# Four graph layers: 64-row tiles instead of zero-padded operands, rows loaded a step ahead, work moved between engines

## The edit

- Scores and the products with V of both attention layers, and the third layer's product of `A` and `Wh`, run as matmuls of 32 or 64 rows that use different row and column tiles of the array. The zero-padded tiles and their initial memsets are gone.
- The queue that loads `x` rows runs one step ahead of the other engines.
- First layer: all of the keys are copied by ScalarE (half of them were by VectorE). The keys' projection shares bank 0 with the transposed rows, and the low part of the transposed rows is made at the next step. Scores take four banks; the transpose of the rows stands between those of the two scaled probability tiles.
- Third layer: `Wh` is computed in units of 512, 512, 256, 260, 256 and 260 columns instead of 320, 384 and 324 twice; `hp` uses one bank for each sample of a pair; `ha` lies in two banks and is handed on half by half.
- Fourth layer: the ReLU goes into the scaling by `factor`, the addition of the residual goes from VectorE to GpSimd, and the second exponential comes after the copies of q and k.

The core of the diff:

```diff
-def run_steps(eng, step, groups, lag):
+def run_steps(eng, step, groups, lag, ahead=0):
     head = (lag + 3) // 2 * 2
-    body = (groups - head) // 2 * 2
+    body = (groups - head - ahead) // 2 * 2
...
-        k_bd = sb("k_bd", [P, 2, KC, NB, HPC, S], F32, MOVED)
-        v_bd = sb("v_bd", [P, 2, PAIRS, 2, HH, 2, VW], F32, HELD if direct else MOVED)
-        shifted = sb("shifted", [P, 2, NT, TP * heads, S])
-        prob = sb("prob", [P, 2, NT, TP * heads, S])
-        smax = sb("smax", [P, 2, NT, TP * heads])
-        probT = sb("probT", [P, 2, NT, TP * HH, P], F32, MOVED if direct else HELD)
-        rz = sb("rz", [P, 2, NT, TP * heads])
+        k = sb("k", [P, 2, KC, TOK], F32, MOVED)
+        v = sb("v", [P, 2, PAIRS, 2, HPC, VW], F32, HELD if direct else MOVED)
...
-        B_Q, B_K, B_V, B_PROJ = 1, 2, 1, 3
-        B_S, B_O = 4, 6
-        B_PT = [4, 5] if NT == 2 else [5]
+        B_Q, B_K, B_V, B_PROJ = 1, 0 if direct else 2, 1, 3
+        B_S, B_O = 2 if direct else 4, 6
+        B_PT = [4, 5] if direct else [5]
...
-                gn = ln.group(g)
-                if g.reg is None and g.c == EarlyLoads.FIRST:
+                gn = ln.group(g.back(-1))
...
-            run_steps(sp, step, groups, 3)
+            run_steps(sp, step, groups, 3, ahead=2)
...
+                def evacuate_T(dst, bank, n):
+                    if bq is None:
+                        return nc.scalar.activation(dst[:, b1.slot], ps[:, bank, :].rearrange("p (c t) -> p c t", c=KC), ACT.Copy)
+                    for c in range(KC):
+                        last = nc.scalar.activation(dst[:, b1.slot, c], ps[:, bank, c * TOK:(c + 1) * TOK],
+                                                    ACT.Identity, bias=b_col[:, n, c:c + 1], scale=1.0)
+                    return last
+                if not direct and c2.exists(groups):
                     exponential(0)
                 if b1.exists(groups):
                     after(act, q_in_psum, b1)
                     after(act, scores_in_psum, b1.back(2))
-                    if bq is not None:
-                        for c in range(KC):
-                            last = nc.scalar.activation(q[:, b1.slot, c], ps[:, B_Q, c * TOK:(c + 1) * TOK],
-                                                        ACT.Identity, bias=b_col[:, 0, c:c + 1], scale=1.0)
-                    else:
-                        last = nc.scalar.activation(q[:, b1.slot], ps[:, B_Q, :].rearrange("p (c t) -> p c t", c=KC),
-                                                    ACT.Copy)
-                    last.then_inc(q_ready.sem, 1)
-                if NT == 2 and c2.exists(groups):
+                    evacuate_T(q, B_Q, 0).then_inc(q_ready.sem, 1)
+                if direct and c2.exists(groups):
+                    exponential(0)
+                if b1.exists(groups):
+                    after(act, k_in_psum, b1)
+                    evacuate_T(k, B_K, 1).then_inc(k_ready.sem, 1)
...
+                    prev = ln.group(g.back(1))
                     if gn is not None:
                         ln.statistics(dve, gn, first=True)
+                    if prev is not None:
+                        after(dve, v_in_psum, prev.back(2))
+                        ln.evacuate_lo(dve, prev, B_HT)
...
-                    after(dve, k_in_psum, b1)
-                    after(dve, scores_in_psum, b1.back(2))
-                    for hp in range(HPC // 2, HPC):
-                        r0 = hp * HD
-                        src = ps[r0:r0 + HD, B_K, :].rearrange("p (c b t) -> p c b t", c=KC, b=NB)
-                        dst = k_bd[r0:r0 + HD, b1.slot, :, :, hp, :]
-                        for c in range(KC):
-                            if bk is not None:
-                                last = nc.vector.tensor_scalar(dst[:, c], src[:, c], b_col[r0:r0 + HD, 1, c:c + 1], None, ALU.add)
-                            else:
-                                last = nc.vector.tensor_copy(dst[:, c], src[:, c])
-                    last.then_inc(k_bd_dve_ready.sem, 1)
...
+                    after(pe, k_ready, c2)
+                    after(pe, probT_ready, c2.back(1))
+                    if direct:
+                        after(pe, y_ready, c2.back(2))
+                    for hp in range(HPC):
+                        mask_bank(hp)
+                    for p in range(PAIRS):
+                        for c in range(KC):
+                            col = (p * KC + c) * S
                             for b in range(2):
-                                pb = (t * TP + pl) * 2 + b
-                                for c in range(KC):
-                                    col = pl * heads * S + c * HPC * S
-                                    last = nc.tensor.matmul(
-                                        ps[b * S:(b + 1) * S, B_S + t, col:col + HPC * S],
-                                        q[:, u, c, pb * S:(pb + 1) * S], k_bd[:, u, c, pb],
-                                        start=False, stop=True, skip_group_check=True)
-                        last.then_inc(scores_in_psum.sem, 1)
+                                toks = slice((2 * p + b) * S, (2 * p + b + 1) * S)
+                                for hp in range(HPC):
+                                    r = slice(hp * HD, (hp + 1) * HD)
+                                    last = nc.tensor.matmul(ps[b * S:(b + 1) * S, B_S + hp, col:col + S],
+                                                            q[r, u, c, toks], k[r, u, c, toks],
+                                                            start=False, stop=True, skip_group_check=True)
+                                    if (p, c, b) == (PAIRS - 1, KC - 1, 1) and hp % 2 == 1:
+                                        last.then_inc(scores_in_psum.sem, 1)
...
-                    for t in range(NT):
-                        transpose_prob(weighted, weighted_ready, t)
+                    transpose_prob(weighted, weighted_ready, 0)
                 if gn is not None:
                     if direct:
                         after(pe, ln.hT_lo_ready, gn.back(1))
+                        after(pe, k_ready, b1)
                     else:
                         after(pe, oT_lo_ready, gn.back(3))
                     ln.transpose(pe, gn, B_HT)
+                if direct and c2.exists(groups):
+                    transpose_prob(weighted, weighted_ready, 1)
...
-                            for b in range(2):
-                                for j in range(HH):
-                                    last = nc.tensor.matmul(
-                                        ps[b * S:(b + 1) * S, B_O + p, j * 2 * VW:(j + 1) * 2 * VW],
-                                        probT[:, u, p // TP, (p % TP) * HH + j, b * S:(b + 1) * S],
-                                        v_bd[:, u, p, b, j], start=True, stop=True, skip_group_check=True)
+                            for hp in range(HPC):
+                                col = (p * HPC + hp) * VW
+                                for b in range(2):
+                                    for c in range(KC):
+                                        r = slice(c * S, (c + 1) * S)
+                                        last = nc.tensor.matmul(
+                                            ps[b * S:(b + 1) * S, B_O + c, col:col + VW],
+                                            probT[r, u, 0, hp * PAIRS + p, b * S:(b + 1) * S],
+                                            v[r, u, p, b, hp], start=True, stop=True, skip_group_check=True)
...
+                        after(pe, oT_hi_ready, c2.back(1), apart=core)
+                        for t in range(NT):
+                            after(pe, probT_ready, c2, t + 1, apart=core)
+                            for p in range(PAIRS):
+                                for b in range(2):
+                                    col = (2 * p + b) * S
+                                    for hp in (2 * t, 2 * t + 1):
+                                        for c in range(KC):
+                                            r = slice(c * S, (c + 1) * S)
+                                            last = nc.tensor.matmul(
+                                                ps[hp * HD:(hp + 1) * HD, B_OT + c, col:col + S], v[r, u, p, b, hp],
+                                                probT[r, u, t, (hp - 2 * t) * PAIRS + p, b * S:(b + 1) * S],
+                                                start=True, stop=True, skip_group_check=True)
...
+                if e.exists(groups):
+                    after(pool, t_ready, e)
+                    after_dma(pool, x_res_loaded, e)
+                    after_dma(pool, y_stored, e.back(2))
+                    nc.gpsimd.tensor_tensor(y[:, e.slot], t[:, e.slot], x_res[:, e.slot], ALU.add).then_inc(y_ready.sem, 1)
+            run_steps(pool, step, groups, 3)
...
-                    exponentials(1)
                 if b1.exists(groups):
                     after(act, q_in_psum, b1)
```

(119 more changed lines are left out.)

277 lines of the change are left out of this document (121 added, 156 removed).

## The computation

```python
# attn0: 8 heads of 32, six fixed masks and two from adj; attn1: 4 heads of 64, masked by adj
scores = einsum('bhsd,bhtd->bhst', q, k) * SCALE
scores = where(mask, scores, NEG)
out = einsum('bhst,bhtd->bhsd', softmax(scores), v)      # then @ Wo + bo
# graph2: 4 heads of 256
Wh = einsum('bni,hoi->bhno', h, W) + bW
e = einsum('bhno,hop->bhnp', Wh, attn)
A = tanh(where(adj, einsum('bhnp,bhmp->bhnm', e, Wh), 0))
hp = relu(einsum('bhnm,bhmo->bhno', A, Wh))
ha = concat_heads(hp) @ A_w.T
hf = h @ fc_w.T
coeff = sigmoid(hf @ g1_w.T + ha @ g2_w.T + gbias)
out = hf * coeff + ha * (1 - coeff)
# gated3: 8 heads of 32; cosine of map(h) over a threshold gates the softmax of q k
adj3 = (cos > 0.1) * softmax(scores) * keep
out = relu((adj3 @ sem) @ gcn_W.T / (adj3.sum(-1) + 1))
# each layer: x = x + layer(relu(layernorm(x)))
```

## Where the time went without the edit

| what | us |
|---|---|
| time, median of 3 (range) | 2075.4 (2073.71 to 2076.98) |
| the profiled execution's own time | 2077.76 |
| its span | 2075.8 |
| PE busy | 1953.7 |
| DVE busy | 1450.1 |
| ACT busy | 897.8 |
| POOL busy | 600.1 |
| first layer's key copies: DVE x128 (L747), ACT x128 (L631) | 57.0, 52.3 |
| second layer's key copies on DVE x64 (L749) | 24.6 |

### Profiler output for the unedited kernel

One profiled execution on the slowest core, in us unless ns is written; L12 is line 12 of the kernel. 1 busy time (PEld: TensorE's weight loads), 2 busy tenths in 40 slices (PEclk: granted clock), 3 DMA queues, 4 the chain that ended last, 5 costly groups with the idle time before them and its releaser, 6 DMA issues. The chain is left out here.

```text
span 2075.8 us, 61017 instructions
## 1 busy us (share of the span) xinstructions
PE 1953.7 (94%) x22672; PEld 1834.2 (88%) x22672; DVE 1450.1 (70%) x3183; ACT 897.8 (43%) x1866; POOL 600.1 (29%) x685
## 2 busy tenths in 40 slices
PE   7999999799999889999999999999999798888887
PEld 7888888799999789999999999999999788888886
DVE  6889998577777545555555555555555389999998
ACT  6777777555555422222322232232222244444443
POOL 4555555322222011111011111111111154544443
PEclk9999999999999999999999999999999899999998
DMA  3222222343232201110011110011111012222221
GB/s 100 77 77 62 77 70 69 113 122 93 77 93 81 81 22 32 32 32 21 26 31 31 31 31 29 18 31 31 31 31 31 26 43 61 63 61 62 66 62 58
DMA packets 149378, 113.43 MB, mean 55 GB/s; under 512 B 42945, under 2 KB 148801, under 8 KB 149313
## 3 DMA queue, kind: packets, MB, share of 16 engines
q1 hardware_dynamic: 149312, 112.52, 18.8%
HBM read 78.93 MB, written 33.55 MB: 54 GB/s over the span
## 5 line engine op out<-in xcount | busy, mean ns | idle before, releaser
L275 POOL TENSOR_TENSOR ln_rstd<-ln_var_eps,minus_half 128x2 f32<-128x2 f32 x128 | 90.8, 709 | 798.1 <-DVE ln_var_eps L268 796.9
L1705 ACT ACTIVATE l_cat_hi<-banks 128x512 fp32r<-128x512 f32 x128 | 76.5, 598 | 260.1 <-PE banks L1876 260.1
L182 PE MATMUL banks<-ln_hT_hi,square_w_hi_held 128*128 128x256 f32 x512 | 151.7, 296 | 3.2 <-DVE square_w_lo_held L658 3.2
L292 ACT ACTIVATE ln_h<-ln_x,ln_shift,ln_rstd 128x256 f32<-128x256 f32 x256 | 139.7, 597 | 31.2 <-DVE ln_shift L282 26.7
L182 PE MATMUL banks<-ln_hT_hi,l_g_w_hi 128*128 128x256 f32 x512 | 148.8, 291 | 4.1 <-PEq L1974 4.1
L182 PE MATMUL banks<-l_cat_hi,l_aw_hi 128*128 128x256 f32 x512 | 144.5, 282 | 0.0
L183 PE MATMUL banks<-ln_hT_lo,square_w_hi_held 128*128 128x256 f32 x512 | 143.0, 279 | 0.0
L184 PE MATMUL banks<-ln_hT_hi,square_w_lo_held 128*128 128x256 f32 x512 | 142.6, 279 | 0.0
L184 PE MATMUL banks<-ln_hT_hi,l_g_w_lo 128*128 128x256 f32 x512 | 142.5, 278 | 0.0
L183 PE MATMUL banks<-ln_hT_lo,l_g_w_hi 128*128 128x256 f32 x512 | 142.5, 278 | 0.0
L183 PE MATMUL banks<-l_cat_lo,l_aw_hi 128*128 128x256 f32 x512 | 141.7, 277 | 0.0
(11 more groups left out here) (238 smaller groups left out, 6678.2 us busy)
## 6 DMA issues: line engine op xcount, KB each, us to landing
hidden<-y SPq DMA_DIRECT2D x96, 256.0 KB, 2.1
ln_x<-hidden SPq DMA_DIRECT2D x96, 256.0 KB, 2.8
x_res<-hidden SPq DMA_DIRECT2D x96, 256.0 KB, 3.0
ln_x<-x SPq DMA_DIRECT2D x32, 256.0 KB, 2.9
x_res<-x SPq DMA_DIRECT2D x32, 256.0 KB, 3.1
out<-y SPq DMA_DIRECT2D x32, 256.0 KB, 2.2
l_adj_u<-adj SPq DMA_DIRECT2D x96, 16.0 KB, 2.4
l_stage_attnT<-L_attnT SPq DMA_DIRECT2D x4, 256.0 KB, 3.6
```

The lines of the kernel that those rows point to most:

```text
L182: nc.tensor.matmul(out, lhs(lh), rhs(rh), start=start, stop=False, skip_group_check=True)
L275: self.nc.gpsimd.tensor_tensor(self.rstd[:, g.slot], self.var_eps[:, g.slot], self.core.minus_half[:, 0:PAIRS], ALU.pow).then_inc(self.rst ...
L292: last = self.nc.scalar.activation(self.h[:, u, p, :], self.x[:, u, p, :], ACT.Relu, bias=self.shift[:, u, p:p + 1], scale=self.rstd[:, u, ...
L1705: nc.scalar.activation(cat_hi[:, h * KC:(h + 1) * KC], halves(B_HP[h]), ACT.Relu).then_inc(cat_hi_ready.sem, 1)
```

## Expected

TensorE was taken to bound the third layer and be tighter in the first, VectorE to lead in the fourth. Third 52, first 30, second 22, fourth 14, rows and memsets 2 sum to 120 us, so 1955 us, range 1918 to 2000.

## On the chip

The kernel now needs 5.6% less time.

The changed kernel takes 1959.1 us (median of 4 runs, 1955.7 to 1967.3), the kernel before 2076.2 us beside it: a ratio of 0.9444, 95% interval 0.9413 to 0.9474, or 117 us less. It lies 4 us from the predicted 1955 us. The parts of that sum, though, do not all hold.

A forecast was written before the change was run, and what follows sets the result against it.

The forecast's parts named there:

- Third layer, forecast 52 us: Third layer's product of A and Wh: 64x64 matmuls at 33 ns save about 60 us, less 8 us for new waits.
- First layer, forecast 30 us from the scores: First layer: scores fall from 69.3 to 29.2 us; of the 40 us, 30 expected, as the softmax chain must fit.
- Rows ahead, forecast 2 us: Row loading and set-up: rows loaded earlier and dropped memsets together give 2 us.
- Second layer, forecast 22 us: Second layer: scores and product with V as 64-row tiles save 12 to 15 us each; of 26 us, 22 expected.
- Fourth layer, forecast 14 us: Fourth layer, bounded by VectorE: one addition of 22 us in all goes to GpSimd, which has room; 14 us expected.
- the way to the other side: Third layer: 64x64 tiles don't overlap, some 120 ns each, 240 us instead of 127; about 2130 us; slower had chance 0.03.

## Looking back

### Why the prediction was right, and where its steps were wrong

The main cause of the 117 us is the third layer's own change, above all its product of `A` and `Wh` in tiles of 64x64: with that layer's programs put back alone, the kernel took 2007.5 us instead of 1959.1, and the layer 921.6 us instead of 874.9. Behind it stand rows loaded a step ahead, 28 us when put alone on the kernel before (2046.3 us), and the fourth layer's residual addition on GpSimd, 16 us (1975.6 us with it back on VectorE). The second layer gave 12 us, which was read from its length and not tried alone. The parts don't simply add up: taken out of the changed kernel, the load ahead costs 128 us, more than any other part. The forecast of 1955 us was met because errors in its parts cancelled, and that is luck.

- **Third layer, forecast 52 us, measured 48: the right mechanism, with two sizes off that cancelled.** The step was that TensorE bounds this layer and that 64 products of 64x64 a group cost about 33 ns each instead of the busy time of 127.1 us, which would give 60 us, less 8 us for new waits. By busy time they cost 37 ns, from start to start 34 ns. But from start to start the old product had cost 109 us of the run (1.70 us a block) and not 127, so that it gave 39 us only (1.09 us a block). And in place of new waits an old one went, TensorE's for the split of `ha`, with some 8 us; this is read from TensorE's starts and was not tried alone. That neighbours in different quadrants overlap was shown: with the same matmuls sorted by quadrant their busy time rose from 75.3 to 222.5 us and the time to 2107.7 us.
- **First layer, forecast 30 us from the scores, measured 32 us, and the step was wrong.** The prediction took TensorE's 279 of 300 us busy as a bound. Loading rows ahead, alone on the kernel before, took 24.5 of the 31.8 us without touching a matmul. And with everything changed but the load ahead the layer took 402.3 us, more than the 394.5 us before. What bound it was a loop through VectorE's program, the store and the load: statistics, softmax, y, store, rows of the next step, 11.25 us. The scores did fall from 69.3 to 29.7 us of busy time, and masks and scores by 0.94 us a step from start to start, but some 0.6 us of this went back into products with V in two blocks and into transposes, and 0.3 us a step was left. VectorE's relief was not it either: with four 482 ns copies added again at each step the kernel took 1965.6 us. One thing stays open: the load ahead also freed a small VectorE operation in this loop from a wait behind GpSimd, 0.8 us a step, as much as the step lost (11.4 to 10.55 us). How much of the 24.5 us is this, and how much the load taken out of the loop, the runs don't say.
- **Rows ahead, forecast 2 us: the worst step.** It was put at 2 us, together with the dropped memsets. VectorE's wait for rows summed to only 18 us in the kernel before, because key and value copies filled the rest of the latency; in the changed kernel without the load ahead it summed to 175 us. Alone the load ahead is worth 28 us, and in the changed kernel 128 us: without it the kernel took 2087.6 us. Up to some 30 us of these may come from TensorE's lower clock in the fourth layer of that run (0.94 on average, an estimate).
- **Second layer, forecast 22 us, measured 12: the size was off by what busy time means.** The prediction subtracted busy times. The two groups fell by 14.5 us (37.2 to 22.7) and 12.8 us (35.0 to 22.2) as unions of spans. From the first product with V to the first projection the step took 2.18 us before and 1.82 and 1.67 us by turns after; the layer's step fell from 9.32 to 8.87 us (from the first to the last load of `x_res`), 14 us in 31 steps. A group's span holds a latency tail that the next group covers: the products with V had a span of 1.16 us, but the next matmul started 0.94 us after them; as tiles they have 0.70 us, and the next starts after 0.63 us, or 0.86 us where TensorE idles at issue. VectorE's key copies of this layer (24.6 us) went to ScalarE as well, and this was not tried alone; TensorE was busy in 190 of 190 us before (450 to 640 us), which speaks for the tiles as the cause.
- **Fourth layer, forecast 14 us, measured 26.** The mechanism held: the addition moved to GpSimd gave 16 us, about the 14 expected. The term for the rows was the one missed: the load ahead alone gave 9.8 us there, on the kernel before. On the changed kernel with the addition on VectorE it gave 4.1 us, so up to 6 us may belong to other parts of the change. The move also made the load ahead needed. Without it the layer took 477.2 us, with the addition back on VectorE and still no load ahead 409.3 us. The second exponential behind the copies gave nothing that can be told: put back, 1960.3 us.
- The range of 1918 to 2000 us held the time with room, and the way to the other side, quadrants that do not overlap, turned out a real one, reached by the order of the loops alone: 109 ns each where the prediction said some 120, and 2107.7 us where it said about 2130.

### What to carry to other kernels

Before a wait is priced by the idle time the profile shows, follow one step around: if a load is issued behind a store that waits for this step's result, the loop can set the pace while TensorE and VectorE look 93% and 86% busy, as in the first layer here. Moving work to an engine off the path also moves the moment at which its result is ready, so look at what queue stands behind it. When small matmuls replace wide ones, put neighbours in different tiles of the array, and price the gain from the start of the group to the start of the next one, not from its busy time.

### What the runs showed of the hardware

- Order alone decides whether small tiles pay: 2048 products of 64x64 took 37 ns each with the four quadrants in turn and 109 ns each with one quadrant at a time, while the mean recorded span stayed at 223 and 224 ns.
- A VectorE operation on 128x2 elements (`ln_var_eps`) took 0.85 us where it began while GpSimd's 128x512 subtraction ran (178.12 to 179.40 us, both ended within 0.01 us), and 0.16 us where it did not. From 100 to 340 us it took 0.95 us on average in the kernel before and 0.16 us with rows ahead: so the load ahead also took some 0.8 us a step out of the loop by shifting the two apart. The Trainium skill, SBUF — State Buffer, SBUF: two separate sides, says that a VectorE instruction with two inputs in SBUF and a GpSimd instruction that reads SBUF contend for a shared pair of ports, which the first holds for its whole length while the other blocks fully; the two ends in the trace agree.
- Products with V of 64 rows and 32 columns cost 41 ns each in the first layer (41.7 us for 1024), where the scores' tiles of 32 rows and 64 columns cost 29 ns (29.7 us for 1024). Between the two blocks of products with V TensorE idled 0.2 us for ScalarE and, behind them at every other step, 0.26 us at issue. Why the tiles of V are dearer and why the issue idles was not tried.
